# A four-stage transformer chain: Pool pauses within its runs of scatters, the last mixture is routed in groups of 8, 12, 4, 4 and 4 tiles, and the tile loader reads its registers ahead

### What does this kernel compute?

```python
x = x + _L0_xcond_ref(_layernorm(x), ctx_1024, ...)
x = x + _L0_ffn_ref(_layernorm(x), ...)
x = x + _L1_xcond_ref(_layernorm(x), ctx_1024, ...)
x = x + _L1_ffn_ref(_layernorm(x), ...)
x = x + _L2_xcond_ref(ctx_1024, _layernorm(x), ...)
x = x + _L2_ffn_ref(_layernorm(x), ...)
x = x + _L3_xcond_ref(_layernorm(x), ctx_1024, ...)
x = x + _L3_ffn_ref(_layernorm(x), ...)

def _L2_ffn_ref(h, gate_w, sh_*, rt_gate, rt_up, rt_down):
    logits = h @ gate_w
    top_id = argmax(logits)
    xs = h * sigmoid(max(logits))
    routed = swiglu of xs by the expert top_id
    return swiglu of h by the shared expert + routed

def _L3_ffn_ref(h, Wr, br, W1, b1, W2, b2):
    expert = argmax(h @ Wr.T + br)
    return relu(h @ W1[expert].T + b1[expert]) @ W2[expert].T + b2[expert]
```

### What does the change do?

1. **Pauses.** A new `pause` on POOL fills half of the buffer `xd_all` (128 x 1024 numbers, unused at that time) with zeros and waits for that. `scatter` calls it behind every fourth tile: for step 6 behind the tiles 3, 7, ... 27 (seven times), for step 8 behind the tiles 3, 7, 11 and 15.
2. **Groups of step 8.** They are now 8, 12, 4, 4 and 4 tiles. Group 1 is kept at u = 14, judged at u = 15 and placed at u = 16; group 2 is kept at u = 16 and placed behind the loop; groups 3 and 4 follow in `last_groups`. The scatters of group 1 are no longer called in the attention but first in `mixture(1)`.
3. **`rank`** issues its product with the constant first, and waits for `group_scan` only ahead of the products that need it.
4. **`nearly_out`** is raised by a small fill of a new tile `mark` behind the scatter of tile 29, in place of a semaphore instruction. `keep_clock` behind it has 26 products in place of 28; the one in `last_groups` has 2 in place of 8.
5. **The loader** reads four registers and forms four addresses before it waits for the buffer, and then issues four DMAs.
6. The table of constants has 256 more columns (masks for groups of 8, 12 and 4).

```diff
+            def pause():
+                nonlocal pauses
+                pauses += 1
+                pool.memset(xd_all[:, 0].rearrange("p b j s -> p (b j s)"), 0.0).then_inc(paused, 1)
+                pool.wait_ge(paused, pauses)
...
-                for t in range(8 * q + first, 8 * q + last):
+                for t in range(at + first, at + last):
                     pool.indirect_dma_start(xs_dram[m][:, :], bass.IndirectOffsetOnAxis(dest[:, t:t + 1], 0),
                                             rows_of_x[m][:, t, :], None).then_inc(scattered, 16)
+                    if t % 4 == 3 and t < (28 if m == 0 else 16):
+                        pause()
                     if m == 1 and t == TILES - 3:
-                        pool.sem_inc(nearly_out, 1)
+                        pool.memset(mark[:, :], 0.0).then_inc(nearly_out, 1)
...
-                    if l == 3 and u == UNITS - 1:
-                        scatter(1, 1, 0, 8)
...
-                for q in range(0 if m == 0 else 2, GROUPS):
-                    scatter(m, q, 0, 8)
+                for q in range(m, len(GROUP_TILES[m])):
+                    scatter(m, q, 0, GROUP_TILES[m][q][1])
...
+        GROUP_TILES = [[(8 * q, 8) for q in range(GROUPS)], [(0, 8), (8, 12), (20, 4), (24, 4), (28, 4)]]
+        KEEP_AT, BEST_AT, RANK_AT = {8: 0, 14: 1, 16: 2}, {9: 0, 15: 1, 17: 2}, {10: 0, 16: 1}
...
-                pe.matmul(at, below, flat(one), start=True, stop=False)
-                pe.matmul(at, ones128[:, :], flat(scan), start=False, stop=False)
+                pe.matmul(at, ones128[:, :], region[n], start=True, stop=False)
...
-                pe.matmul(at, ones128[:, :], region, start=False, stop=True).then_inc(group_rank, 1)
+                pe.wait_ge(group_scan, GROUPS * m + q + 1)
+                pe.matmul(at, below, flat_part(m, 1, q), start=False, stop=False)
+                pe.matmul(at, ones128[:, :], flat_part(m, 4, q), start=False, stop=True).then_inc(group_rank, 1)
...
-                    keep_clock(psP[1], 28)
+                    keep_clock(psP[1], 26)
...
-                for k in range(tiles):
-                    g, j = k // 4, k % 4
-                    if j == 0 and g >= 2:
+                for g in range(tiles // 4):
+                    if g > 0:
+                        for j in range(4):
+                            sp.reg_load(rows[j], slot_row[0:1, 4 * g + j:4 * g + j + 1])
+                    at = [sp.snap(rows[j], min_val=0, max_val=XS_ROWS - 128) for j in range(4)]
+                    if g >= 2:
                         sp.wait_ge(e_xT, before + 4 * g - 4)
...
+                    for j in range(4):
+                        sp.dma_start(by_row(xl[g % 2], m)[:, j, :], xs_dram[m][bass.ds(at[j], 128), :]).then_inc(tiles_loaded[g % 2], 16)
```

More of the change, by code:

```diff
@@ L71, in constants @@
         "below": -1.0 * (p[:, None] > p[None, :]),
-        "not_first8": np.tile(np.arange(8) > 0, NE)[None, :] + 0 * p[:, None],
-        "region": (p[:, None] == 0) * (np.repeat(np.arange(NE) * TOK, 8)[None, :] - 1.0),
+        **{f"not_first{n}": np.tile(np.arange(n) > 0, NE)[None, :] + 0 * p[:, None] for n in (8, 12, 4)},
+        **{f"region{n}": (p[:, None] == 0) * (np.repeat(np.arange(NE) * TOK, n)[None, :] - 1.0) for n in (8, 12, 4)},
         "idx_row": np.arange(S)[None, :] + 0 * p[:, None],
@@ L367, in build @@
         nearly_out = sem("nearly_out")
+        mark = sb("mark", [128, 1])
+        paused = sem("paused")
         chain_step = sem("chain_step")
@@ L973, in attention @@
                         update(u - 2)
-                    if l == 3 and u in (10, 14):
-                        place(1, (u - 10) // 4)
+                    if l == 3 and u in RANK_AT:
+                        place(1, RANK_AT[u])
                     behind = 2 if l == 3 else 3
@@ L992, in four_norms, with keep_logits @@
                 newton(slice(4 * j, 4 * j + 4), chain_step, CHAIN_STEPS * j + 5, group_norm, 2 * j + 1)
[L994 to L997, removed]
+            def keep_logits(q):
+                first, n = GROUP_TILES[1][q]
+                at = LOGIT_AT[first]
+                v.wait_ge(pair_logits, (first + n) // 2)
+                v.tensor_tensor(part(1, 0, q), psT[:, at:at + NE * n].rearrange("p (t e) -> p e t", e=NE),
+                                rb[:, :].unsqueeze(2).broadcast_to([128, NE, n]), ALU.add).then_inc(logits_kept, 1)
             def best_of(m, q):
-                lg, one, diff, eq, scan, _ = ROUTE[m]
+                lg, one, diff, eq = [part(m, j, q) for j in range(4)]
+                first, size = GROUP_TILES[m][q]
                 n = GROUP_STEPS * (GROUPS * m + q)
-                ts = slice(8 * q, 8 * q + 8)
-                by_tile = lambda x: x[:, q].rearrange("p e t -> p t e")
-                over = lambda j: gate[:, j, ts].unsqueeze(1).broadcast_to([128, NE, 8])
+                ts = slice(first, first + size)
+                by_tile = lambda x: x.rearrange("p e t -> p t e")
+                over = lambda j: gate[:, j, ts].unsqueeze(1).broadcast_to([128, NE, size])
                 if m == 0:
@@ L1043, in last_groups @@
                                     ALU.mult, ALU.add).then_inc(row_norm_v, 1)
[L1044 to L1047, removed]
+                for q in (3, 4):
+                    keep_logits(q)
+                    best_of(1, q)
+                    rank_of(1, q, rank_at(q))
+                    place(1, q)
             def dispatch():
@@ L1918, in attention @@
                         route_pair(u - PAIR_AT)
-                    if l == 3 and u in (10, 14):
-                        rank(1, (u - 10) // 4, psT[:, 352:416])
+                    if l == 3 and u in RANK_AT:
+                        rank(1, RANK_AT[u], rank_at(RANK_AT[u]))
                     if 1 <= u <= UNITS:
@@ L1936, in last_groups @@
             def last_groups():
-                rank(1, 2, psT[:, 352:416])
+                rank(1, 2, rank_at(2))
                 pe.wait_ge(row_norm, 2 * PAIRS + 2)
```

100 lines of the change are left out of this document (54 added, 46 removed).

### What does the profiler show before the change?

The page is one execution under the profiler, slowest core; times in us unless marked ns, Lnnn a source line. Parts: engine busy times, 40 slices in busy tenths (PEclk is TensorE's granted clock), DMA queues, the critical chain, the costliest instruction groups (busy, mean ns, idle before and its releaser), DMA issues. The chain is left out here.

```text
span 1159.4 us, 32951 instructions
## 1 busy us (share of the span) xinstructions
PE 964.9 (83%) x12742; PEld 724.9 (63%) x12743; DVE 752.9 (65%) x1646; ACT 592.8 (51%) x1229; POOL 367.4 (32%) x404
## 2 busy tenths in 40 slices
PE   4789998888998989999757896988948998787993
PEld 2457765465676646777546665677625776566893
DVE  5678876468888667887576733555397886542442
ACT  2646666644655565666466631244534765522551
POOL 5043311235333014332000044255704325233442
PEclk8899999999999999999987987999979998878997
DMA  7599950000000000000200101122300111111225
GB/s 230 158 334 305 291 133 1 3 7 3 2 3 3 2 1 2 3 3 3 87 1 1 37 28 33 41 67 69 94 0 20 39 38 48 40 50 52 67 61 163
DMA packets 82354, 73.11 MB, mean 63 GB/s; under 512 B 7664, under 2 KB 77488, under 8 KB 82224
## 3 DMA queue, kind: packets, MB, share of 16 engines
q1 hardware_dynamic: 76944, 61.49, 19.0%
q0 software_dynamic: 4608, 9.50, 2.5%
q10 hardware_dynamic: 672, 0.27, 0.1%
HBM read 24.42 MB, written 46.59 MB: 61 GB/s over the span
## 5 line engine op out<-in xcount | busy, mean ns | idle before, releaser
L1520 ACT ACTIVATE P_t<-ps_pt 128x512 f32<-128x512 f32 x256 | 145.8, 596 | 146.3 <-PE ps_pt L1841 133.6
L1855 PE MATMUL psT<-VB,P_t 128*64 128x18 f32 x4096 | 167.7, 215 | 35.8 <-ACT P_t L1520 27.3
L1855 PEld LDWEIGHTS psT<-VB,P_t 128*64 128x64 f32 x4096 | 141.9, 139 | 75.1 <-ACT P_t L1520 55.6
L903 DVE TENSOR_REDUCE mx<-ps_sc 128x16 f32<-128x1024 f32 x128 | 150.2, 1215 | 21.7 <-PE ps_sc L1829 18.3
L1841 PE MATMUL ps_pt<-cst,work 128*128 128x128 f32 x1024 | 152.6, 282 | 0.0
L914 DVE TENSOR_TENSOR work<-ps_sc,mx 128x1024 f32<-128x1024 f32 x128 | 150.1, 1214 | 0.0
L1483 ACT ACTIVATE work<-work 128x1024 f32<-128x1024 f32 x128 | 128.2, 1049 | 34.4 <-DVE work L914 34.1
L1841 PEld LDWEIGHTS ps_pt<-cst,work 128*128 128x128 f32 x1024 | 113.3, 143 | 5.5 <-ACT work L1483 1.5
L724 POOL DMA_INDIRECT ys_dram<-work,to_row x80 | 78.2, 977 | 108.8 <-DVE to_row L1393 45.1
L611 POOL TENSOR_TENSOR kbh<-KT,cst 128x512 f32<-128x512 f32 x64 | 65.2, 1039 | 142.6 <-PE ps_sc L1829 108.6
L611 POOL TENSOR_TENSOR rt<-KT,cst 128x512 f32<-128x512 f32 x64 | 65.4, 1043 | 122.9 <-PE ps_sc L1829 122.9
(11 more groups left out here) (331 smaller groups left out, 1654.6 us busy)
## 6 DMA issues: line engine op xcount, KB each, us to landing
xs_dram<-slots SPq DMA_DIRECT2D x1, 17160.0 KB, 57.6
xs_dram<-slots SPq DMA_DIRECT2D x1, 17028.0 KB, 122.8
QT<-ys_dram SPq DMA_DIRECT2D x8, 512.0 KB, 6.4
work<-xs_dram SPq DMA_DIRECT2D x40, 65.0 KB
work<-xs_dram SPq DMA_DIRECT2D x40, 64.5 KB
VB<-L_ffn_W1b_in SPq DMA_DIRECT2D x8, 258.0 KB
ctxT<-ctxT_in SPq DMA_DIRECT2D x4, 512.0 KB, 6.2
X<-x_in SPq DMA_DIRECT2D x4, 512.0 KB, 8.1
```

The source lines that it names most:

```text
L903: v.tensor_reduce(mx4[:, :, HPR * t:HPR * t + HPR], sc[:, :, HPR * t:HPR * t + HPR], AX.X, ALU.max).then_inc(max_ready, 1)
L1520: act.activation(P_t[:, 512 * c:512 * c + 512], ps_pt[:, 512 * (c % 2):512 * (c % 2) + 512], ACT.Copy).then_inc(p_evac, 1)
L1855: mm = pe.matmul(psT[64 * b:64 * b + 64, 144 * t + 18 * g:144 * t + 18 * g + 18], P_t[:, at:at + 64], VB[:, UNIT * u + 2 * t + b, g, :, :] ...
```

### How fast was the old version?

| | us |
|---|---|
| median of 3 runs | 1155.35 (1152.33 to 1158.91) |
| the profiled execution, its own time | 1161.24 |
| its span, first to last instruction | 1159.4 |
| PE busy in the span | 964.9 |
| DVE busy | 752.9 |
| ACT busy | 592.8 |
| POOL busy | 367.4 |

### What was predicted before the run?

PE was taken to bound most of the time, the change acting on stretches where PE idles. Terms -11.5, -1.5, -0.7, -2.1 and +0.5 sum to -15.3 us; 12.4 was taken from the median 1155.35: 1143 us, range 1137 to 1160.

### Faster or slower?

The edit saved 1.6% of the run time.

| | before | after |
|---|---|---|
| median, same chip | 1157.13 us (4 runs, 1152.33 to 1162.97) | 1142.74 us (4 runs, 1135.35 to 1144.78) |
| ratio, with its 95% interval | | 0.9843 (0.9803 to 0.9883) |
| profiled execution, its own time | 1161.24 us | 1141.25 us |
| its span | 1159.4 us | 1139.4 us |

The change makes the kernel faster by 14.4 us in the medians (12.4 were forecast), and by 20.0 in the profiled pair. Lines move: POOL's scatter is L670 now (L647), the fill L655, SP's load L582 (L567), DVE's shared add L1119 (L1092), PE's shared products L2154 (L2120), its scores L1856 (L1829), its idle products L1772 (L1745), its transposes and products of the experts L2205, L2214 and L2222 (L2171, L2180, L2188).

The account below looks back on a forecast made before the run.

Parts of the forecast that it names:

- Step 6, -11.5: Dispatch of step 6: pauses between scatters bring PE's first transpose earlier; -11.5 us, ends -13 and +3.2.
- the hole: Step 6 before the change: 12.4 us from PE's shared products' end to DVE's start on them, while POOL scatters.
- The further hole of 1.5: Step 6: a hole of 1.5 us in one of the other runs of scatters, called likely.
- a run of scatters can hold back the signals between the other engines until it breaks off: Steps 6 and 7: reading of three places where the release came 0.7 to 2.5 us after POOL stopped.
- The Trainium skill's rule: DMA engines serve 16 queues in turn, so pauses free nothing; by it the first rival's 1157 us holds, chance 0.25.
- that packet: Step 6: one instruction-queue packet, read as falling into the 12.4 us stretch and passing among the scatters.
- Group 0, -1.5: Attention of step 7: a pause shrinks a 3.4 us hole to about 1.9; -1.5 us, ends -3 and +1.9.
- Group 1 and the tail, -0.7: End of step 7: 7.28 us unknown release leaves the attention, then POOL's 24 scatters lead; -0.7 us, ends -3 and +11.
- the slower rival: End of step 7: 24 scatters hold PE, POOL runs dry, scatters end 11 us late; 1169 us, chance 0.17.
- Start of the experts, -2.1: Experts' start: PE starts 0.2 us later but warm, first tiles give back 2 to 3; -2.1 us, ends -3.5 and +1.
- The table's +0.5: Table of constants grows by 131 kB: +0.5 us, at most 1.3, nothing if the weights' loads hide it.
- the halving: Profiled execution lay 5.9 us above the median; gain taken as 12.4 us, halfway between 15.3 and 9.4.

Follow-up runs that it names:

- one_pause: The changed kernel with a single pause in step 6, behind tile 11, in place of seven; step 8 unchanged: 1153.88 us, ratio 0.9942.
- spread: The changed kernel with a fill of 192 numbers behind every scatter of tiles 0 to 27 and 0 to 15, replacing 1024 behind every fourth: 1143.26 us.
- long_pause: The changed kernel with step 6's seven pauses replaced by one break of three fills (3.3 us) behind tile 11: 1151.75 us, ratio 0.9911.
- no_pause: The changed kernel with every pause left out; groups, loader, mark and idle products stay: 1160.87 us, ratio 0.9998 to the kernel before.
- pauses_only: The kernel before with the pauses alone added, at the same tiles, and its old groups: 1143.80 us, ratio 0.9844.
- only_step6: The changed kernel with the seven pauses of step 6 and none in step 8: 1148.36 us, ratio 0.9894.
- groups_8_8_8_4_4: The changed kernel with step 8's groups of 8, 8, 8, 4, 4, eight scatters back in the attention, 22 idle products: 1151.89 us, ratio 0.9896.

### Why was the prediction right, and where it wasn't?

**Step 6, -11.5: right in place, and 1.6 us short in size.** From the first scatter to PE's first transpose it is 53.1 us after and 66.2 before: -13.1. The fill took 0.96 to 0.98 us (0.95 forecast), the break 1.24 (1.23), the rest of the hole 1.55 (1.5), and the last scatter ended 47.1 us behind the first (46.9). POOL's waits for `dest` are gone. The further hole of 1.5 that I took off as likely didn't show on this chain; that is the difference.

**The step that failed is a sentence: "a run of scatters can hold back the signals between the other engines until it breaks off".** In one_pause POOL broke off for 1.24 us and nothing came; in spread POOL broke off for no more than 0.57 us among these scatters and nothing was held up for long. What the runs show in its place: scatters that start every 1.26 to 1.30 us hold PE's results up for many us, at 1.41 in part, at 1.52 hardly, beside step 6. Behind a dense run the first release mostly comes later the longer it was: 0.7 us behind three scatters, 1.0 behind four (686.77 - 685.72), 1.6 behind eight, 2.1 behind twelve (long_pause), 1.8 and 2.5 behind sixteen (no_pause). That looks like work that piles up while scatters are denser than something can serve; what that is no run here shows. It would fit a pause that is shorter than the longest release: runs of four pile up little. I was right on the changed kernel because its pauses do both, break the run and slow it down (1.49 us a scatter on average); which of the two did it there the runs don't separate.

**The Trainium skill's rule** ("DMA: Bandwidth & Descriptors", section SWDGE vs HWDGE vs iDMA), that each DMA engine serves its queues in turn, would have made the pauses worthless. pauses_only (0.9844 with nothing but pauses) speaks against using it for these waits. It may still hold for the DMA queues themselves, which no run here tests: the DMA share was 0.15 in the hole and 0.13 in the stretch without one, and what was late are results of PE. I also misread: by narrower windows of the same trace that packet falls between 688.0 and 688.5 us, ahead of the hole, and none falls in 690 to 703. So it doesn't show that anything passed during the hole; it does speak against a wait for instructions, since DVE and ACT went on at 702.21 and 702.26 without a packet of that queue.

**Group 0, -1.5:** -2.2. **Group 1 and the tail, -0.7:** -0.6, from -19.6 to -20.2. The 7.28 us and the cold stretch did leave the attention, and POOL's lead did take them. But the bound was too kind on why it held: the slower rival's way, PE held by 24 scatters until POOL runs dry, is real (POOL waits for 3.58 us in no_pause and 3.67 in only_step6, less than the 11 I had put on it), and step 8's pauses kept it away, as these two runs show.

**Start of the experts, -2.1: wrong, about +0.2.** This is the one term of the sum that failed. PE started 0.8 us later against POOL's last scatter by DVE's first copy (I had 0.2), as the 26 idle products (25 in the trace) behind a cold wait took 8.19 us where I had scaled 7.7 from the earlier trace rows. The warm start gave 2.0 back by the fourth copy (shift -21.4), within my 2 to 3; 1.4 of that are lost again around the 20th tile, and the copies end at -20.0. What bounds the later tiles I hadn't looked at. The table's +0.5 can't be read: ahead of the dispatch the changed kernel is 1.4 us earlier, not later.

**The median.** I halved the profiled execution's 5.9 us. The profiled pair did hold 4.7 us that aren't the change's, of which 3.4 are PE's clock at the dispatch's start, and the medians differ by 5.6 less than the pair; the forecast of 1143 came out at 1142.74. Part of that is luck. Without the 4.7 the pair gives -15.3, the sum to a tenth, since step 6 and group 0 gave 2.3 us more than their terms and the experts' start 2.3 less; and the halving had no row behind it.

### What carries over to other kernels?

Where engines stand still beside a run of indirect DMAs and the trace names no releaser, slow the run down a little: a small fill behind every scatter (0.27 us) did as much here as long pauses, and one of 0.17 us less than half of it. Measure it from an instruction that both kernels share, since what lies ahead differed by nearly as much as the gain (12.8 us against 14.4). And a gain upstream is worth only what the next leader leaves of it: 8 us at unit 15 became 0.6 behind POOL's scatters.

### What was not expected of the hardware?

- PE's results reach the others late at certain paces of POOL's scatters, up to 12.4 us, while PE itself goes on issuing. Every late row named here waits for a product of PE; since its ends are modelled in the trace, whether the products or their signals were late stays open.
- Late results can come through one by one in the middle of a run (694.72 and 696.16 in one_pause, the next at 697.63), which the picture of piled-up work doesn't explain.
- A run of four with its pause wasn't enough beside the attention (DVE idle for 6.10 us in groups_8_8_8_4_4, 3.1 behind the products' end), where pauses_only, with the same pieces at the same unit, waited for 3.82 us, 1.0 behind it. What decides there is open.
- A fill of 1024 numbers holds up DVE too. In the changed kernel DVE's L1099 on 128x8 numbers takes 1.26 us (691.46 to 692.72) where POOL's fill runs from 691.71 to 692.69; without a fill beside it the same line takes 0.16 to 0.17. Beside spread's short fills it takes at most 0.26 (698.18).
